# The first context load: issued by ScalarE on its own queue, not third by the sync engine

### What is the reference?

```python
def block(x, ctx, g_xattn, g_ffn, Wq, bq, Wk, bk, Wv, bv, Wo, bo, W_r, W_k, W_v, mu_r, mu_k):
    q = heads(layernorm(x) @ Wq.T + bq)
    k, v = heads(ctx @ Wk.T + bk), heads(ctx @ Wv.T + bv)
    scores = q @ k.T / 4, with -inf where |i - j| > 64
    x = x + tanh(g_xattn) * (merge(softmax(scores) @ v) @ Wo.T + bo)
    h = layernorm(x)
    prev = h moved down one token, zeros first
    r = sigmoid((mu_r * h + (1 - mu_r) * prev) @ W_r.T)
    kk = relu((mu_k * h + (1 - mu_k) * prev) @ W_k.T) ** 2
    return x + tanh(g_ffn) * r * (kk @ W_v.T)
```

### What was edited?

The issue of the context load of batch 0 leaves the sync engine's list, where it was third, and becomes the first instruction of ScalarE, ahead of the table load; it then uses ScalarE's own queue. The sync engine issues all that follows one place earlier. Sizes, semaphores and waits stay as they are.

```diff
             sp.dma_start(x_in[0][:], x[0]).then_inc(x_loaded[0], 16)
             sp.dma_start(first[:], first_in).then_inc(cols_loaded, 16)
-            sp.dma_start(ctx_in[0][:], ctx_t[0]).then_inc(ctx_loaded[0], 16)
             load_half("q", 0)
             load_half("k", 1)
             load_half("q", 1)
...
+            act.dma_start(ctx_in[0][:], ctx_t[0]).then_inc(ctx_loaded[0], 16)
 
             nc.scalar.activation(table_tile[:], nc.const_aps.tensor(0.0, (P, 1), F32), ACT.Exp)
             act.wait_ge(cols_loaded, 16)
```

### Where does the old version spend its time?

One profiled execution on the slowest core, in us unless ns is written; L12 is line 12 of the kernel. 1 busy time (PEld: TensorE's weight loads), 2 busy tenths in 40 slices (PEclk: granted clock), 3 DMA queues, 4 the chain that ended last, 5 costly groups with the idle time before them and its releaser, 6 DMA issues.

```text
span 65.8 us, 1727 instructions; the slowest of 8 cores (64.6 to 65.8 us)
## 1 busy us (share of the span) xinstructions
PE 58.5 (89%) x574; PEld 41.0 (62%) x574; DVE 45.1 (69%) x209; ACT 33.4 (51%) x79; POOL 34.4 (52%) x73
## 2 busy tenths in 40 slices
PE   4997589999996999999999999998689999989910
PEld 1332478677764757748666887655477986869800
DVE  0032587599949797995979571979379995994360
ACT  5300022852778567976756787292265085393300
POOL 4005992407970056849573856799703756644200
PEclk9999999999999999999999999999999999999999
DMA  0763898960000000000000000000000000003122
GB/s 0 208 142 100 232 316 271 293 252 25 5 12 2 0 2 0 12 0 7 5 0 7 12 0 2 0 0 0 0 10 0 0 0 0 0 0 105 64 80 80
DMA packets 2697, 3.70 MB, mean 56 GB/s; under 512 B 320, under 2 KB 1536, under 8 KB 2688
## 3 DMA queue, kind: packets, MB, share of 16 engines
q1 hardware_dynamic: 2688, 3.58, 18.5%
HBM read 3.02 MB, written 0.52 MB: 54 GB/s over the span
## 4 chain that ended last, share of the span: by engine, by line
PE 62%; DMA 10%; POOL 8%; DVE 6%; ACT 4%; issue 3%; SPq 3%
PE ps L248 14%; PE ps L212 12%; PE ps L206 10%; DMA weight_k<-w_k 10%; PE ps L309 6%; PE ps L256 5%; PE ps L353 4%; POOL probs L1013 4%; POOL probs L1016 3%; PE ps L336 3%; PE ps L321 3%; ACT probs L619 2%; PE ps L295 2%; DVE mix_k L876 2%; DVE result L908 1%
## 5 line engine op out<-in xcount | busy, mean ns | idle before, releaser
L795 DVE CUSTOM_DVE_ANT_0 masked<-ps,mask 128x192 bf16<-128x192 f32 x64 | 18.5, 353 | 3.5 <-issue 2.8
L1013 POOL TENSOR_SCALAR_AFFINE_SELECT probs<-probs 128x256 f32<-128x256 f32 (+2 forms) x16 | 8.8, 550 | 10.4 <-ACT probs L612 8.6
L248 PE MATMUL ps<-k_rows,q_rows 32*128 32x192 f32 x128 | 11.5, 344 | 0.4
L256 PE MATMUL ps<-q_rows,k_rows 32*128 32x192 f32 x128 | 11.5, 346 | 0.0
L248 PEld LDWEIGHTS ps<-k_rows,q_rows 32*128 32x128 f32 x128 | 8.4, 184 | 3.7 <-issue 2.1
L612 ACT ACTIVATE probs<-ps 128x384 f32<-128x384 f32 x20 | 8.6, 490 | 3.1 <-PE ps L256 3.0
L256 PEld LDWEIGHTS ps<-q_rows,k_rows 32*128 32x128 f32 x128 | 8.2, 184 | 0.8 <-issue 0.8
L1016 POOL TENSOR_SCALAR_AFFINE_SELECT probs<-probs 128x256 f32<-128x256 f32 (+2 forms) x16 | 8.3, 519 | 0.0
L309 PE MATMUL ps<-probs,v_aug 128*32 128x192 f32 x128 | 6.4, 330 | 0.7 <-POOL probs L1016 0.7
L371 PE MATMUL ps<-const-bfloat16-1.0 128*128 128x512 bf16 x14 | 5.4, 566 | 0.8 <-PEq L1180 0.8
L619 ACT ACTIVATE probs<-ps 128x768 f32<-128x768 f32 x6 | 4.5, 808 | 2.4 <-PE ps L256 2.4
(11 more groups left out here) (78 smaller groups left out, 109.9 us busy)
## 6 DMA issues: line engine op xcount, KB each, us to landing
x_in<-x SPq DMA_DIRECT2D x2, 256.0 KB, 5.3
ctx_in<-ctx_t SPq DMA_DIRECT2D x2, 256.0 KB, 6.4
out<-result SPq DMA_DIRECT2D x4, 128.0 KB, 1.8
weight_q<-w_q SPq DMA_DIRECT2D x2, 128.0 KB, 6.3
weight_v<-w_v SPq DMA_DIRECT2D x1, 256.0 KB, 7.5
weight_o<-w_o SPq DMA_DIRECT2D x1, 256.0 KB, 7.6
weight_kf<-w_kf SPq DMA_DIRECT2D x1, 256.0 KB, 8.1
weight_r<-w_r SPq DMA_DIRECT2D x1, 256.0 KB, 8.0
```

The source lines that it names most:

```text
L248: return nc.tensor.matmul(score_bank(h, l)[:, c * BAND:(c + 1) * BAND], q_rows[b][lane, f, e, c * P:(c + 1) * P], k_rows[b][lane, f, e, c ...
L256: return nc.tensor.matmul(shifted_bank(x, l)[:, c * BAND:(c + 1) * BAND], k_rows[b][lane, f, e, c * P:(c + 1) * P], q_rows[b][lane, f, e, ...
L795: last = nc.vector.tensor_tensor_reduce(out=masked[:, h % 2, l, c, :], in0=score_bank(h, l)[:, c * BAND:(c + 1) * BAND], in1=mask[:, c, :] ...
L1013: nc.gpsimd.affine_select(out=tile[:, :, 0:first], in_=tile[:, :, 0:first], compare_op=ALU.is_ge, fill=fill, base=HALF if c == 0 else 0, p ...
```

### How fast was the old version?

| | |
|---|---|
| time, median of 2 runs | 69.08 us (68.32 to 69.85) |
| profiled execution, its own time | 67.61 us |
| its span on the slowest core (core 0) | 65.8 us |
| its span on cores 1 to 7 | 65.0, 64.9, 64.6, 64.6, 65.4, 65.2, 65.5 us |
| busy on core 0: PE, DVE, POOL, ACT | 89%, 69%, 52%, 51% |
| x: issue by the sync engine, median time to landing (2 loads) | 0.79 us, 5.3 us |
| `first`: issue, time to landing | 1.24 us, 3.3 us |
| context: median time to landing (2 loads) | 6.4 us |
| ScalarE's table load | 0.79 us, for 1.28 us |

### What was predicted before the run?

The prediction took the slowest core's wait for loads at the start as the bound, reaching the end whole. A gain of 1.27 us less a give-back of about 0.75, some 0.5 us off, gave 68.6 us, range 67.6 to 69.8.

### What happened to the run time?

Slower: a run takes 2.8% more time than it did.

| | before | after |
|---|---|---|
| median of all executions | 67.63 us (10 runs, 67.25 to 69.85) | 70.81 us (11 runs, 68.94 to 71.36) |
| ratio after / before | | 1.028, 95% interval 1.023 to 1.033 |
| profiled execution: its time, its slowest span | 67.61 us, 65.8 us | 71.02 us, 69.2 us |

The kernel became 2.8% slower, about 1.9 us. The ratio rests on the shorter executions of each kernel alone (slowest spans of 67.1 to 68.0 us after the change), so it is smaller than the quotient of the two medians, and the profiled execution, one of the longer ones, shows the loss larger than the ratio does.

What follows compares the result with a forecast made beforehand.

Steps and rivals of the forecast that it cites:

- what the start gains or loses arrives whole: From the first scores to the span's end, cores 0 and 4 both need 54.0 to 54.1 us, so start changes reach the end.
- the wait for the context goes away: At the start of TensorE on core 0, the change removes the 1.04 us wait for the context of batch 0.
- the forecast 1.27 us: Best-case gain at the first scores: slow core 0 (11.79 us) behaves like core 4 (10.52 us), 1.27 us less.
- sharing holds x back by up to 0.75 us: During the initial loads, 262 KB of context beside x on full DMA engines (353 GB/s) delays x by up to 0.75 us.
- a context with its own queue is in before the lull: At the start, the context should land before the DMA engines fall to 16 GB/s at 4.5 us.
- The forecast's own case for a slower kernel: Columns and first key weights land some 1.5 us later, four warm-ups behind them; about 70.0 us, chance of over 2% slower 0.11.
- The base of the forecast: Time of the kernel before from which the forecast was reckoned down: 69.08 us, to reach 68.6 us.

### Why was the prediction wrong?

The main cause, stated outright: the context, issued at 0.79 us at the same moment as x, moves its 262 KB beside x and ahead of the first key weights and bias columns (`first`). x and `first` then land 1 to 3 us later on the slower cores. TensorE's first keys and transposes need both, so it idles, and on the worst cores it comes back at about half its rate. With the context issued by the same engine on the same queue at 1.55 us, the kernel took 1.008 of the time before (1.002 to 1.013) instead of 1.028.

- **That what the start gains or loses arrives whole: right.** From the first scores to the end of the span it is 54.0 us on core 3 and on core 0 after the change, as before it.
- **That the wait for the context goes away: right**, on all cores, though on the slowest only because `first` came later still. It was not worth the forecast 1.27 us; the best cores after the change (64.8 us) are no better than the best before (64.6).
- **That sharing holds x back by up to 0.75 us, worked out from 262 KB at 353 GB/s: too small.** The statistics of x began 1.4 us later in the median of the cores (3.88 to 5.25 us) and 2.0 us later on the worst (4.40 to 6.43). The sum took for all cores the full rate of core 0; core 3 moved 176 to 262 GB/s between 2.5 and 3.5 us after the change. With all 14 warm-up matmuls ahead of TensorE's wait for `first`, where what is left is mostly x, the kernel took 1.016 of the time before. On core 3 x alone would have held the transposes to about 9.65 us, an estimate from the 3.22 us between statistics and transposes where only x was waited for; they began at 7.41 us before the change and at 10.85 after it, so about 2.2 of these 3.4 us are x and the rest is `first`, with the slow matmuls behind it.
- **That a context with its own queue is in before the lull, and nothing worse follows: this is the step that failed.** The lull is the stretch around 4.5 us in which the DMA engines of core 0 moved only 16 GB/s. On core 0 the context was in by 4.6 us; on core 3, the slowest, it landed at about 6.6 us, 5.8 us after its issue. And the sum had no term for `first`, the load behind x: on core 3 it landed 6.19 us after its issue, against 3.1 us on the same core before, and TensorE waited 2.21 us for it. The forecast's own case for a slower kernel, that the first key weights slip into the lull and land late with four warm-ups behind them, had 70.0 us as its time and a chance of only 0.11; that `first` would be late, and that the keys would wait for it, is what happened. That it is the lull that catches it fits the sums in part (580 KB had gone through on core 0 before the change when the lull was deepest, less than the 663 KB of x, context and `first`) and is not shown: core 7 had no lull after the change and its `first` landed at 6.5 us. That the context's bytes ahead of the others are enough for a loss, without a second queue, is shown by the kernel that has one queue with the context first: it took 1.017 of the time before (1.008 to 1.027).
- **What neither the forecast nor its case for a slower kernel had: the price of the idle time.** After 2.2 to 2.9 us without work TensorE came back with matmuls of nearly twice the length (1.86 to 1.89 us instead of 1.05 for four warm-ups; granted clock 0.50 on cores 1 and 5), for another 1.5 to 2.7 us on the slowest cores. With 18 warm-ups instead of 10 ahead of the wait and the loads nearly as late, the ratio was 1.014 instead of 1.028.
- **The base of the forecast was too high.** 68.6 us was reckoned down from 69.08, the median of two executions, one of them 69.85; ten executions gave 67.63. Against its base the case for a slower kernel forecast 0.9 us more; about 1.9 were measured.

The change spread the DMA issues over two engines as if that made room. The Trainium skill, page "DMA: Bandwidth & Descriptors", section "Issuing engines are not separate DMA queues", says that transfers from all engines end up on the same 16 DMA engines and interleave, and that a second issuer saves sequencer time alone. This case agrees: what it saved was 0.9 us of issue time for the context (1.70 to 0.79), and x paid for it with 1.4 us. The Trainium skill, page "TensorE: Matmul & The Clock Gate", section "HAM oscillation — how this bites in real kernels", tells of a matmul kernel in which the wait for each load lets TensorE fall back to its lower clock; core 1 agrees, with 2.55 us of idle time ahead of a stretch at 0.50.

### What carries over to other kernels?

When a load is issued earlier, ask which load it now overtakes, add up the bytes up to the last one that the first consumer needs, and compare the sum with what the DMA engines moved by the moment of need in the trace. The sum is a lower bound: here `first` landed 1.0 to 1.7 us after the engines had moved that many bytes. A load that looks late may be late on purpose: order by the moment of need, whichever queue it is on. On eight cores price the change on the unluckiest core, and add what an idle TensorE costs afterwards: here, on core 3, `first` at 7.4 us instead of 4.3 and x at 6.4 instead of 3.9 made the span 4.6 us longer (64.6 to 69.2).

### What did the runs show of the hardware?

- The DMA engines have a lull between about 4.5 and 6 us on most cores, in the kernel before and in the changed one (16 GB/s at 4.5 us on core 0 before, 57 GB/s at 5.0 us on core 3 after). Some have none: core 7 after the change stayed at 212 GB/s or more from 4 to 7 us. What makes it was not tried.
- An issue on ScalarE's queue does not wait for a table load or activation written ahead of it: written behind both, it went out at 0.85 us while the table load ran from 0.79 to 2.07. With a semaphore wait ahead of it, it went out at 1.55 us.
- The granted clock does not show every slow stretch. On core 3 after the change all windows read 1.00 while four key matmuls took 1.91 us instead of 1.02. The Trainium skill, page "TensorE: Matmul & The Clock Gate", section "Seeing it yourself", warns that such records can be unreliable; this trace agrees, and the durations are the safer reading.
- How long TensorE idled does not settle whether it comes back slow: 1.14 us was followed by slow matmuls on core 2 with one queue and the context first (1.89 us for four warm-ups), 1.35 us was not on core 7 of the changed kernel (1.04 us), nor were 2.88 us on core 7 with `first` issued ahead of x (0.63 us for the four transposes that followed; they took 1.06 us on core 3 of the changed kernel, where TensorE was slow).
